# A state-space layer with a norm guard: the squares of the norm as TensorE products, and seven of C's states on GpSimd

**Profiler page.** The page is one execution under the profiler, slowest core; times in us unless marked ns, Lnnn a source line. Parts: engine busy times, 40 slices in busy tenths (PEclk is TensorE's granted clock), DMA queues, the critical chain, the costliest instruction groups (busy, mean ns, idle before and its releaser), DMA issues.

```text
span 734.8 us, 12812 instructions
## 1 busy us (share of the span) xinstructions
PE 609.5 (83%) x3988; PEld 475.4 (65%) x3988; DVE 578.9 (79%) x918; ACT 581.4 (79%) x1218; POOL 591.2 (80%) x567
## 2 busy tenths in 40 slices
PE   5697989889979988998998999898888794279874
PEld 3345767757757775776766776676677684169764
DVE  5687899899899988989998999989897972833221
ACT  4899989999999998999999999999978731224330
POOL 4487889999999998999998999998797850177774
PEclk9799899999999998999999999999977876579998
DMA  5441423154145314614441362354215102146651
GB/s 158 118 155 42 149 78 114 63 151 148 59 144 154 120 59 127 174 61 141 149 125 63 104 193 61 108 151 127 82 55 177 47 16 73 48 117 213 173 182 48
DMA packets 61736, 83.17 MB, mean 113 GB/s; under 512 B 14999, under 2 KB 47545, under 8 KB 61673
## 3 DMA queue, kind: packets, MB, share of 16 engines
q1 hardware_dynamic: 57896, 76.07, 34.3%
q0 software_dynamic: 2560, 6.08, 2.7%
q10 hardware_dynamic: 1216, 0.27, 0.2%
HBM read 69.81 MB, written 12.80 MB: 112 GB/s over the span
## 4 chain that ended last, share of the span: by engine, by line
ACT 30%; PE 19%; issue 19%; POOL 14%; DVE 13%; DMA 3%; POOLq 0%; DVEq 0%; SPq 0%; ACTq 0%
ACT z L1098 11%; DVE h L1367 8%; ACT ps L989 8%; PE ps L1725 6%; POOL h L855 6%; PE ps L1617 3%; POOL h L869 3%; DMA z<-rows_d,gidx 2%; POOL z L365 2%; ACT L1059 2%; ACT dtb L1059 1%; ACT xx L1016 1%; POOL out_dram L373 1%; PE ps L1699 1%; PE ps L601 1%
## 5 line engine op out<-in xcount | busy, mean ns | idle before, releaser
L1367 DVE TENSOR_TENSOR_SCAN h<-ps,h 128x902 f32<-128x902 f32 x204 | 320.3, 1609 | 34.3 <-ACT ps L989 24.5
L855 POOL TENSOR_TENSOR h<-u,scr 128x640 f32<-128x640 f32 x208 | 298.1, 1462 | 2.4
L1725 PEld LDWEIGHTS ps<-h,ident 128*128 128x128 f32 x1632 | 240.1, 200 | 24.0 <-issue 22.4
L1725 PE MATMUL ps<-h,ident 128*128 128x160 f32 x1632 | 244.6, 311 | 3.3 <-issue 3.3
L1098 ACT ACTIVATE z<-dtb,asc 128x240 f32<-128x240 f32 x576 | 237.3, 484 | 0.3
L989 ACT ACTIVATE ps<-z 128x820 f32<-128x820 f32 (+1 forms) x208 | 138.2, 689 | 18.3 <-DVE h L1367 10.0
L869 POOL TENSOR_TENSOR h<-h,scr 128x960 f32<-128x960 f32 (+1 forms) x52 | 105.8, 2034 | 1.1 <-DVE h L1383 1.1
L1418 DVE TENSOR_TENSOR h<-h,ps 128x640 f32<-128x640 f32 (+2 forms) x169 | 106.4, 642 | 0.2
L1617 PE MATMUL ps<-xnT,wT 128*128 128x488 f32 x144 | 76.7, 648 | 0.3 <-ACT xnT L974 0.3
L1699 PE MATMUL ps<-sqb,sel 128*8 128x32 f32 x832 | 33.8, 195 | 38.3 <-ACT sqb L999 28.4
L1699 PEld LDWEIGHTS ps<-sqb,sel 128*8 128x8 f32 x832 | 27.3, 91 | 53.7 <-ACT sqb L999 46.1
(11 more groups left out here) (193 smaller groups left out, 818.4 us busy)
## 6 DMA issues: line engine op xcount, KB each, us to landing
scr<-b_d SPq DMA_DIRECT2D x52, 640.0 KB, 4.6
scr<-c_d SPq DMA_DIRECT2D x52, 240.0 KB, 4.2
z<-in_L_ffn_w_dram SPq DMA_DIRECT2D x32, 256.0 KB, 2.7
cdg<-cdg_d SPq DMA_DIRECT2D x52, 93.8 KB, 2.1
xx_d<-xx SPq DMA_DIRECT2D x8, 256.0 KB, 2.0
xxr<-xx_d SPq DMA_DIRECT2D x8, 256.0 KB, 2.7
rows_d<-h2b SPq DMA_DIRECT2D x16, 120.0 KB, 2.0
rows_d<-xxr SPq DMA_DIRECT2D x16, 120.0 KB, 2.3
```

Source lines behind the costliest of these rows:

```text
L855: pool.tensor_tensor(o.rearrange("p (n b) t -> p n b t", b=B), us.unsqueeze(1).to_broadcast([P, nn, B, SEG]), bb[:, S % RING, n0 * BS:(n0 ...
L1367: dve.tensor_tensor_scan(hs, region(G)[:, 0:(r1 - r0) * SLOT], hs, 0.0, ALU.mult, ALU.add).then_inc(gscan, 1)
L1725: pe.matmul(ps[:, YB, 0:H * BS], ident[:], hr[:, :, n * B:(n + 1) * B, 0:SEG], start=(n == 0), stop=False)
```

**Starting point.**

| | before |
|---|---|
| median of 3 runs | 735.98 us |
| the profiled execution: its own time, its span | 736.63 us, 734.8 us |
| mean granted TensorE clock, share of full speed | 0.924 |
| busy, of the span: TensorE matmul, weight load | 83%, 65% |
| busy, of the span: VectorE, ScalarE, GpSimd | 79%, 79%, 80% |
| busy in 60 to 580 us, the segments: matmul, VectorE, ScalarE, GpSimd (of 520 us) | 461.7, 471.1, 490.3, 470.4 us |
| chain that ended last: ScalarE, TensorE, issue, GpSimd, VectorE | 30%, 19%, 19%, 14%, 13% |

**Task.**

```python
def step(h, inp):
    dA_t, dB_t, x_t, C_t, t = inp
    h = h * dA_t + dB_t * x_t[:, :, None]
    nrm = jnp.sqrt(jnp.sum(h * h, axis=(1, 2), keepdims=True))
    fac = jnp.minimum(20.0 / (nrm + 1e-08), 1.0)
    h = jnp.where(t % 10 == 0, h * fac, h)
    y = jnp.einsum('bdn,bn->bd', h, C_t) + D_param * x_t
    return (h, y)
```

**Change tried.** ScalarE's squares and their buffer go. TensorE takes, for each of the 32 groups of 8 rows, the last states as weights and as moving data, and adds the 32 products, 8 by 8, in PSUM; the sums of squares of the 8 sequences stand on the diagonal. The first 26 groups are taken after the third scan, the other six after the fourth. VectorE scales the 8x8 block and takes the maximum with a guard (a huge number off the diagonal), GpSimd raises the block to the power -0.5 in one operation where it had an addition and a power on 8x1, and a matmul with ones spreads the factors. `spread_c(S, 1)` always comes before `norm_sum` now. `CP0`, the number of states that VectorE multiplies by C, is 9 where it was 10, so GpSimd has seven.

```diff
-    CP0 = 10
+    SQPAIR = 26
+    CP0 = 9
     CGRP = [(0, 6), (6, CP0)]
...
             def root(k):
                 pool.wait_ge(s8_ready, k + 1)
-                pool.tensor_tensor(nrm8[:], s8[:], guard8[:], ALU.add).then_inc(nrt_done, 1)
-                pool.wait_ge(nrt_done, k + 1)
-                pool.tensor_tensor(fac8[:], nrm8[:], neghalf_e[0:B, 0:1], ALU.pow).then_inc(rec_done, 1)
+                pool.tensor_tensor(fac8[:], s8[:], neghalf8[:], ALU.pow).then_inc(rec_done, 1)
...
-            def square_last(S, part):
-                act.wait_ge(gscan, NG * S + 3 + part)
-                if part == 0:
-                    act.wait_ge(nrm_done, S + 1)
-                r0, r1 = ((0, SQROW), (SQROW, ROWS))[part]
-                act.activation(sqb[:].rearrange("p (b r) -> p r b", b=B)[:, r0 // B:r1 // B, :],
-                               rows(h, S % RING)[:, r0:r1, SEG].rearrange("p (r b) -> p r b", b=B),
-                               ACT.Square).then_inc(sq_done, 1)
...
             def take_norm(k):
                 dve.wait_ge(nrm_done, k + 1)
-                dve.tensor_reduce(s8[:], ps[0:B, YB, NCOL:NCOL + H * NST], AX_X, ALU.add).then_inc(s8_ready, 1)
+                dve.scalar_tensor_tensor(out=s8[:], in0=ps[0:B, CBANK[1], NCOL:NCOL + B], scalar=1.0 / MAX_NORM ** 2,
+                                         in1=guard8[:], op0=ALU.mult, op1=ALU.max).then_inc(s8_ready, 1)
...
-            def norm_sum(k):
-                pe.wait_ge(sq_done, 2 * k + 1)
-                at_least(pe, yg_done, k - 1)
...
-                for b in range(B):
-                    ins = pe.matmul(ps[0:B, YB, NCOL:NCOL + H * NST], sel[:, b, :], sqb[:, b * H * NST:(b + 1) * H * NST],
-                                    start=(b == 0), stop=(b == B - 1))
-                ins.then_inc(nrm_done, 1)
+            def norm_sum(k, part):
+                if k == 0:
+                    pe.wait_ge(pre_done, 3)
+                    hl = rows(h, 2)[:, :, 1]
+                else:
+                    pe.wait_ge(gscan, NG * (k - 1) + 3 + part)
+                    at_least(pe, cm_done, 4 * (k - 1))
+                    pe.wait_ge(s8_ready, k)
+                    hl = rows(h, (k - 1) % RING)[:, :, SEG]
+                for n in range(*((0, SQPAIR), (SQPAIR, H * NST))[part]):
+                    hn = hl[:, n * B:(n + 1) * B]
+                    ins = pe.matmul(ps[0:B, CBANK[1], NCOL:NCOL + B], hn, hn, start=(n == 0), stop=(n == H * NST - 1))
+                if part == 1:
+                    ins.then_inc(nrm_done, 1)
...
             def norm_spread(k):
                 pe.wait_ge(rec_done, k + 1)
-                pe.matmul(ps[:, YB, FCOL:FCOL + B], fac8[:, 0:1].to_broadcast([B, P]), ident[0:B, 0:B],
-                          start=True, stop=True).then_inc(fac_done, 1)
+                at_least(pe, yg_done, k - 1)
...
+                pe.matmul(ps[:, YB, FCOL:FCOL + B], ones_w[0:B, :], fac8[:], start=True, stop=True).then_inc(fac_done, 1)
...
                 spread_c(S, 0)
-                if s == 1 or w == NWIN - 1:
-                    spread_c(S, 1)
...
-                norm_sum(S + 1)
-                if s != 1 and w < NWIN - 1:
-                    spread_c(S, 1)
+                spread_c(S, 1)
+                norm_sum(S + 1, 0)
+                norm_sum(S + 1, 1)
```

More of the change, by code:

```diff
@@ L26 @@
 MAX_NORM = 20.0
+GUARD_OFF = 3e38
 def at_least(eng, sem, n):
@@ L58, in mamba_moe @@
     NG = len(GRAN)
-    SQROW = 208
-    CP0 = 10
+    SQPAIR = 26
+    CP0 = 9
     CGRP = [(0, 6), (6, CP0)]
@@ L86, in mamba_moe @@
         ident = sb("ident", [P, P])
-        sel = sb("sel", [P, B, B])
         ones_w = sb("ones_w", [P, P])
@@ L105, in mamba_moe @@
         nbias2 = sb("nbias2", [P, TILES])
-        guard8 = sb("guard8", [B, 1])
+        guard8 = sb("guard8", [B, B])
+        neghalf8 = sb("neghalf8", [B, B])
         neghalf_e = sb("neghalf_e", [P, TILES])
@@ L123, in mamba_moe @@
         b0s = sb("b0s", [P, B])
-        s8 = sb("s8", [B, 1])
-        nrm8 = sb("nrm8", [B, 1])
-        fac8 = sb("fac8", [B, 1])
+        s8 = sb("s8", [B, B])
+        fac8 = sb("fac8", [B, B])
         xt = sb("xt", [P, TILES, DM])
@@ L159, in mamba_moe @@
         FCOL = H * BS
-        NCOL = FCOL + B
-        LCOL = NCOL + H * NST
+        LCOL = FCOL + B
+        NCOL = (CP0 - CGRP[1][0]) * BS
         def cols(t, hf):
@@ L215, in mamba_moe @@
         exp_done = sem("exp_done"); bm_done = sem("bm_done"); gscan = sem("gscan")
-        sq_done = sem("sq_done"); nrm_done = sem("nrm_done")
-        s8_ready = sem("s8_ready"); fac_done = sem("fac_done")
-        nrt_done = sem("nrt_done"); rec_done = sem("rec_done")
+        nrm_done = sem("nrm_done"); s8_ready = sem("s8_ready"); guard_s = sem("guard_s")
+        fac_done = sem("fac_done")
+        rec_done = sem("rec_done")
         h0_ready = sem("h0_ready"); cb_done = sem("cb_done"); cm_done = sem("cm_done"); cp_done = sem("cp_done")
@@ L1169, in _ @@
                     steps_tanh(v1, 0, 24, 28)
-                if S + 1 < NSEG:
-                    square_last(S, 0)
                 if S == 0:
@@ L1187, in _ @@
                     steps_tanh(v1, 0, 28, 29)
-                if S + 1 < NSEG:
-                    square_last(S, 1)
                 if S == 0:
@@ L1251, in _ @@
             dve.memset(z[:, 14 * P:16 * P], 0.0).then_inc(const_dve, 1)
-            dve.memset(sel[:], 0.0).then_inc(const_dve, 1)
-            dve.memset(guard8[:], (1e-8 / MAX_NORM) ** 2)
+            dve.memset(neghalf8[:], -0.5).then_inc(const_dve, 1)
             dve.memset(spb[:], -0.0505 * 0.5 / 0.0495)
@@ L1257, in _ @@
             dve.memset(ones_b[:], 1.0)
-            dve.wait_ge(const_dve, 4)
-            dve.memset(bass.AP(tensor=sel[:].tensor, offset=sel[:].offset, ap=[sel[:].ap[0], [B + 1, B]]),
-                       1.0 / MAX_NORM ** 2)
             dve.memset(cdg[:], 0.0).then_inc(const_dve, 1)
@@ L1460, in _ @@
             dve.wait_ge(const_pool, 2)
+            dve.tensor_scalar(guard8[:], ident[0:B, 0:B], -GUARD_OFF, GUARD_OFF, ALU.mult, ALU.add).then_inc(guard_s, 1)
+            dve.wait_ge(guard_s, 1)
+            dve.tensor_scalar(guard8[:], guard8[:], (1e-8 / MAX_NORM) ** 2, None, ALU.add).then_inc(guard_s, 1)
+            dve.wait_ge(guard_s, 2)
             for hf in range(H):
@@ L1491, in _ @@
             h_first = rows(h, 2)[:, :, 1]
-            dve.tensor_tensor(sqb[:].rearrange("p (b r) -> p r b", b=B), h_first.rearrange("p (r b) -> p r b", b=B),
-                              h_first.rearrange("p (r b) -> p r b", b=B), ALU.mult).then_inc(sq_done, 1)
             make_gate(0, 0)
@@ L1689, in route, with norm_spread @@
                 ins.then_inc(lg_done, 1)
-            def norm_sum(k):
-                pe.wait_ge(sq_done, 2 * k + 1)
+            def norm_sum(k, part):
[12 more added lines that the diff above has]
+                    ins.then_inc(nrm_done, 1)
+            def norm_spread(k):
+                pe.wait_ge(rec_done, k + 1)
                 at_least(pe, yg_done, k - 1)
@@ L1697, in norm_sum @@
                     at_least(pe, lg_ready, w)
-                for b in range(B):
-                    ins = pe.matmul(ps[0:B, YB, NCOL:NCOL + H * NST], sel[:, b, :], sqb[:, b * H * NST:(b + 1) * H * NST],
-                                    start=(b == 0), stop=(b == B - 1))
-                ins.then_inc(nrm_done, 1)
-            def norm_spread(k):
-                pe.wait_ge(rec_done, k + 1)
-                pe.matmul(ps[:, YB, FCOL:FCOL + B], fac8[:, 0:1].to_broadcast([B, P]), ident[0:B, 0:B],
-                          start=True, stop=True).then_inc(fac_done, 1)
+                pe.matmul(ps[:, YB, FCOL:FCOL + B], ones_w[0:B, :], fac8[:], start=True, stop=True).then_inc(fac_done, 1)
             def spread_c(S, j):
@@ L1761, in _ @@
             turn_x(1)
-            norm_sum(0)
+            pe.wait_ge(w_out, 1)
+            norm_sum(0, 0)
+            norm_sum(0, 1)
             norm_spread(0)
@@ L1766, in _ @@
             pe.wait_ge(const_dve, 6)
-            pe.wait_ge(w_out, 1)
             for done in (cs_ready, bsb_ready, b0_ready):
```

**Outcome.** Change in run time: +23.9%.

The changed kernel takes 909.23 us (907.42 to 910.2), where the kernel before took 733.46 us on the same chip: a ratio of 1.2391, 95% interval 1.2365 to 1.2418. The 176 us come to 3.4 us in each of the 51 segments that the norm closes.

A forecast was written before the change was run, and what follows sets the result against it. It took one loop through four nearly full engines as the bound. Per segment 0.6 + 0.2, less 0.16 on VectorE and about 0.3 of scan waits, gave 0.3 to 0.35 us, some 16 us overall: 752 us, range 720 to 776.

The forecast's parts named there:

- the loop: Each segment's chain of restart, sum_y and the scans, norm, factor, restart, on which the segment was said to turn.
- The power on 8x8: GpSimd's power in the norm: guessed at 1.3 us, where addition and power took about a microsecond.
- puts 0.2 us on the loop: GpSimd's longer power and seventh state together use up its slack and add 0.2 us a segment.
- The 64 small products: TensorE's squares for the norm: 1.6 to 1.9 us, half the extra 1.2 hidden, norm read 0.6 us later.
- the scans' waits for its decays: ScalarE, freed of 44.5 us of squares, cuts part of 24.5 us of scan waits, about 0.3 us a segment.
- GpSimd's seventh state: GpSimd's multiplication by C gets one more state, costing 0.34 us a segment.
- eats GpSimd's remaining slack: The seventh state's 0.34 us and the 1.3 us power were to leave GpSimd no spare time.
- The strongest way to the other side: Products at half cost or hidden in TensorE's waits, ScalarE the true limit: near 715 us; chance of faster 0.30.

**Why the prediction was wrong.**

The prediction said 752 us, 720 to 776; it had the side right and a tenth of the size: 16 us forecast, 176 measured. The side was not luck, since the products that it counted on the loop are a part of the loss. But two terms make some 134 of the 176 us by the figures below: one that it did not have, and one that it sized far too small.

The main cause has two parts, each measured by taking it away:

- **A collision that was not in the sum, 76 us.** `make_xc`, an operation of VectorE with both inputs in SBUF that makes an input of later projections twice in a window, waits while GpSimd executes. In the kernel before, GpSimd did a small addition between the reading of the norm and the power; VectorE issued `make_xc` in that moment, took 0.65 us, and GpSimd's power waited a little. The change drops the addition, so GpSimd's power starts first, and `make_xc` then stands through the power, `c_last` (GpSimd's states times C) and often three of the `products` (the inputs of the next scans): 5.5 us on average, up to 8.5, where it took 0.7 before. With `make_xc` moved to a moment when GpSimd waits for the norm, and nothing else, the time fell from 909.2 to 832.8 us. And the kernel before with only its addition taken away rose from 734 to 812.5 us. The prediction priced the power on GpSimd against the addition and power that it replaced, and asked of no VectorE operation what GpSimd does beside it.
- **The power on 8x8, some 58 us by an estimate.** The step "the power on 8x8 may take 1.3 us, my guess", which with GpSimd's seventh state "puts 0.2 us on the loop", failed. It takes 1.63 us, where addition and power had taken about 0.8 (0.19 and 0.65 us on average). The forecast compared with a microsecond, from one segment in which `make_xc` held up the power to 0.87 us. The trace of before held the price: 0.53 us for one column, 1.01 us for the four columns of the layer norms' powers, so 0.16 us a column, and 1.65 us for eight. It was on the loop: with `make_xc` moved, TensorE (`norm_spread`) waited 64.7 us for it and VectorE (`restart`) 47.9 us behind TensorE; with the short power these waits were 15.8 and 5.2 us. And its price was more than its length: with `make_xc` moved and the power of one column only (which leaves out the factors of seven sequences), 1.1 us shorter, the kernel fell from 832.8 to 755.1 us, 78 us or 1.5 us a segment. The change had lengthened the way from the reading of the norm to the end of the power by only 0.8 of these 1.1 us (median 1.05 us before, 1.86 after), which at the same price is some 58 us, an estimate. The trace shows one source of the price beyond the length: after TensorE's wait for the power the granted clock was 0.54 for 3.5 us, and two matmuls of a projection took 2.00 us for 1.09. Over the segments, from 100 us on, the granted clock was 0.90 with the long power (to 640 us), 0.93 with the short one (to 580) and 0.96 in the kernel before (to 560). That the wait itself brings the clock down was not tried apart from the rest.

The other terms:

- The 64 small products: forecast at 1.6 to 1.9 us, measured at 1.77 us a segment. On the loop they were forecast at 0.6 us a segment, for being 1.2 us longer than the products before; leaving out half of them, 0.8 us, gave back 27 us (755.1 to 728.1 us), 0.5 us a segment. At that price the 1.14 us more than the 0.63 of before would be some 38 us, or 0.75 us a segment, an estimate: this step was about right. The price of all 64 was not measured.
- ScalarE: the scans' waits for its decays were to fall by part of 24.5 us, some 0.3 us a segment. All waits of the scans fell from 34.3 to 10.5 us, but in a kernel that runs slower anyway. At about the time of before (728.1 us, with the short power and half of the products) the scans waited 15.4 us for the decays, so the squares were worth some 9 us. The gain was given back: VectorE waits 70.4 us for the products ahead of reading the norm, where it had waited 9.8.
- GpSimd's seventh state: 0.34 us forecast, 0.31 measured, and counted against the time because it "eats GpSimd's remaining slack". With `make_xc` moved and that state back on VectorE, the kernel took 837.0 us and not less than 832.8. This step was wrong: GpSimd waited 96.6 us in all for the reading of the norm, so it had time for the state.
- "The strongest way to the other side" assumed that ScalarE was the true limit. It was one of four near-full engines, and the change that relieved it lengthened the loop that passes through the other three.

The Trainium skill, page "SBUF — State Buffer", section "Who interferes with whom", says that a VectorE instruction with two SBUF inputs contends with a GpSimd instruction that reads SBUF, and: "Issue order, not op shape, decides who blocks." This case agrees on both counts. `make_xc` took 0.65 us in the kernel before, where it came 0.18 us ahead of the power of one column, and 8.46 us in that kernel without its addition, where it came 0.24 us behind the same power. And `make_gate`, of the same kind and size but with one input in PSUM, took 0.66 us in the changed kernel, though it came 0.25 us behind a power of 1.63 us.

**What to carry to other kernels.**

Before shortening a chain that crosses VectorE and GpSimd, list VectorE's operations with two SBUF inputs, and look in the timeline at which GpSimd operations they meet and who starts first; put them where GpSimd waits for something that VectorE has yet to deliver. When a GpSimd operation on a chain grows, take its cost per column from other rows of the same operation rather than guess, and where TensorE waits for it, look at the granted clock after the wait too. A change that takes work from an engine can lose by what the engine does earlier.

**What the runs showed of the hardware that was not expected.**

- `make_xc` did not get in when GpSimd's first operation ended, but stayed out through operations that follow each other without a pause: 8.44 us in the changed kernel, across a power of 1.63 us, a multiplication of 2.36 us and three products of some 1.4 us each. In the kernel before without its addition it stayed out through a power of 0.53 us, a multiplication of 2.06 us and all four products. The longest stalls have the same length in both, 8.44 to 8.48 us. Whether that is chance, and what lets `make_xc` in at last, was not tried.
- GpSimd's power goes by columns, not by the 8 or 128 partitions: 0.53 us for 8x1, 1.01 us for 128x4, 1.63 us for 8x8, which lie on one line, 0.37 us and 0.16 us a column.
- Products of 8x8 on 128 rows followed each other every 25 ns (64 in 1.77 us, the first result's 0.18 us taken off), where the products of 8x32 in the kernel before came every 29 (16 in 0.63 us, less 0.19): four times fewer columns gained next to nothing.
